# An audio tower on eight cores: frames loaded as whole rows by token tile, evictions split into 253 and 115 columns, program orders redone

**Trace summary.** One profiled execution on the slowest core, in us unless ns is written; L12 is line 12 of the kernel. 1 busy time (PEld: TensorE's weight loads), 2 busy tenths in 40 slices (PEclk: granted clock), 3 DMA queues, 4 the chain that ended last, 5 costly groups with the idle time before them and its releaser, 6 DMA issues.

```text
span 100.7 us, 1877 instructions; the slowest of 8 cores (96.6 to 100.7 us)
## 1 busy us (share of the span) xinstructions
PE 88.9 (88%) x646; PEld 64.2 (64%) x646; DVE 61.5 (61%) x146; ACT 58.2 (58%) x101; POOL 45.1 (45%) x59
## 2 busy tenths in 40 slices
PE   6996989149999999999999999998979999999940
PEld 3432567047886446637999996875568876577930
DVE  0008941907395189867499797987894946807410
ACT  3107803624394930959799999997969438282000
POOL 7900040805059532393961824777636052097000
PEclk9997559995899999999999999999999999999999
DMA  2767895599711989933991000599490000000341
GB/s 25 149 189 162 196 330 207 167 299 279 257 36 35 294 287 369 360 119 97 339 357 55 0 0 0 96 355 356 118 336 4 0 0 10 0 0 0 113 136 50
DMA packets 14215, 15.56 MB, mean 155 GB/s; under 512 B 985, under 2 KB 12415, under 8 KB 14206
## 3 DMA queue, kind: packets, MB, share of 16 engines
q1 hardware_dynamic: 13102, 13.35, 42.6%
q10 hardware_dynamic: 1104, 2.10, 8.3%
HBM read 14.69 MB, written 0.75 MB: 153 GB/s over the span
## 4 chain that ended last, share of the span: by engine, by line
PE 68%; DMA 14%; issue 7%; ACT 5%; SPq 2%; DVE 0%; ACTq 0%
PE acc L365 18%; PE acc L368 9%; PE s_bank L365 8%; DMA row_stage<-in_ffn_units 8%; DMA row_stage<-in_x_rows 7%; PE acc L470 5%; PE unit_bank L582 5%; PE s_bank L368 4%; PE acc L427 2%; PE o_bank L519 2%; ACT w_stage L724 2%; PE o_bank L365 2%; PE s_bank L590 2%; PE unit_bank L398 1%; PE o_bank L398 1%
## 5 line engine op out<-in xcount | busy, mean ns | idle before, releaser
L365 PE MATMUL acc<-weights,acts 128*115 128x512 f32 (+4 forms) x80 | 24.8, 417 | 0.0
L365 PEld LDWEIGHTS acc<-weights,acts 128*115 128x115 f32 (+3 forms) x80 | 14.9, 201 | 4.9 <-issue 1.9
L368 PE MATMUL acc<-weights,acts 128*115 128x512 f32 (+4 forms) x40 | 14.3, 406 | 0.0
L935 POOL TENSOR_TENSOR weights<-w_stage,weights 128x512 fp32r<-128x512 f32 x4 | 5.1, 1276 | 18.5 <-ACT weights L694 18.5
L956 POOL TENSOR_TENSOR qkv<-qkv,cos_all 128x506 f32<-128x506 f32 (+3 forms) x5 | 5.9, 1172 | 6.7 <-DVE swapped L1156 6.7
L368 PEld LDWEIGHTS acc<-weights,acts 128*115 128x115 f32 (+3 forms) x40 | 7.6, 195 | 1.9
L1109 DVE TENSOR_TENSOR weights<-w_stage,weights 128x512 fp32r<-128x512 f32 (+1 forms) x6 | 5.2, 859 | 5.2 <-ACT weights L694 5.2
L946 POOL TENSOR_TENSOR wqkv_lo<-wqkv_stage,wqkv_hi 128x1024 fp32r<-128x1024 f32 x3 | 7.4, 2454 | 1.7 <-ACT wqkv_hi L718 1.7
L694 ACT ACTIVATE weights<-w_stage 128x512 fp32r<-128x512 f32 x8 | 4.7, 620 | 4.3 <-DMA w_stage<-in_W 4.3
L724 ACT ACTIVATE w_stage<-w_stage 128x1024 f32<-128x1024 f32 x6 | 6.1, 1049 | 0.0
L724 ACT ACTIVATE unit_stage<-unit_stage 128x1024 f32<-128x1024 f32 x6 | 6.1, 1048 | 0.0
(11 more groups left out here) (176 smaller groups left out, 203.5 us busy)
## 6 DMA issues: line engine op xcount, KB each, us to landing
unit_stage<-in_ffn_units SPq DMA_DIRECT2D x3, 1024.0 KB, 9.6
w_stage<-in_ffn_units SPq DMA_DIRECT2D x3, 1024.0 KB, 7.5
row_stage<-in_ffn_units SPq DMA_DIRECT2D x2, 1024.0 KB, 10.2
w_stage<-in_W ACTq DMA_DIRECT2D x3, 512.0 KB, 10.7
wqkv_stage<-in_Wqkv SPq DMA_DIRECT2D x3, 512.0 KB, 9.0
w_stage<-in_Wo SPq DMA_DIRECT2D x1, 1024.0 KB, 12.7
w_stage<-in_W ACTq DMA_DIRECT2D x2, 256.0 KB, 5.5
row_stage<-in_x_rows SPq DMA_DIRECT2D x4, 128.0 KB
```

What stands on the lines that cost most here:

```text
L365: nc.tensor.matmul(bank, lhs, rhs, start=first and n == 0, stop=False)
L368: return nc.tensor.matmul(bank, lhs, rhs, start=False, stop=last)
L935: nc.gpsimd.tensor_tensor(w_lo[:, k, :], w_raw[:, k, :], w_hi[:, k, :].bitcast(F32), ALU.subtract).then_inc(w_lo_s[True], 1)
```

**Starting point.**

| what | value |
|---|---|
| time, median of 3 runs | 101.24 us (100.56 to 102.09) |
| the profiled execution: its time; span of its slowest core | 102.49 us; 100.7 us |
| PE (TensorE) busy | 88.9 us (88%), 646 multiplies |
| DVE (VectorE), ACT (ScalarE), POOL (GpSimd) busy | 61.5, 58.2, 45.1 us |
| moved by DMA | 15.56 MB, 14215 packets |
| chain that ended last | PE 68%, DMA 14%, issue 7%, ACT 5% of the span |

**Task.**

```python
x = x[:, :23 * 16, :].reshape(128, 23, 1024)        # 2944 tokens of 1024 features
h = layer_norm(x, g1, b1, 1e-6)
h = layer_norm(einsum("bpd,dh->bph", h, W) + b, g2, b2, 1e-6)      # W is 1024 x 512
h = h + attention(_layernorm(h))   # 512 wide, 16 heads, 4 key groups, rope, causal; Wq, Wk, Wv, Wo
soft = sigmoid(pweight) - sigmoid(nweight)          # 512 x 512 x 4 bits
weight = einsum("oin,n->oi", soft, exps * sigmoid(mask_weight)) * scale
h = h + (_layernorm(h) @ weight.T + bias)
```

**Change tried.** Frames come in three transfers, one for each tile, of whole 4 KB rows: tile 0 first on ScalarE's queue, tile 1 and tile 2 on SyncE's. W goes over both queues. A bank now takes two blocks of the early 253 tokens (x_turn 0 to 3), or four blocks of the late 115 (x_turn 4 and 5), and the high and low parts are written by one instruction for the early tokens and one for the late tokens of each block. The order of the lists is changed on all engines, in the later stages too; the multiplies are the same ones.

```diff
-X_GROUP, X_BANKS = 2, 3
+X_BANKS = 3
+X_PAIR, X_FOUR, X_AT = 2, 4, 2 * P
+X_TURNS = KX // X_PAIR + KX // X_FOUR
...
-            def load_frames(i, j):
+            def load_frames(j):
                 t, m = TILES[j]
-                cols = slice(i * X_GROUP * P, (i + 1) * X_GROUP * P)
-                sp.dma_start(x_rows[0:m, j, cols], x_rows_in[t:t + m, cols]).then_inc(x_here[i], 16)
+                sp.dma_start(x_rows[0:m, j, :], x_rows_in[t:t + m]).then_inc(x_here[j], 16)
...
-            load_frames(0, 1)
+            load_columns()
+            load_gates()
             load_row_vectors()
...
+            load_frames(1)
+            load_w(0)
+            load_w(2)
+            load_frames(2)
             load_wqkv(0)
             load_wqkv(1)
+            load_b()
+            load_tables()
             load_unit(0)
...
-            def x_turn(k):
+            def x_turn(n):
                 pe.wait_ge(ident_set, 1)
-                pe.wait_ge(x_here[k // X_GROUP], 16 * NT)
-                if k >= X_BANKS:
-                    pe.wait_ge(x_lo_s, k - X_BANKS + 1)
-                elif k == X_BANKS - 1:
+                if n >= X_BANKS:
+                    pe.wait_ge(x_lo_s[0], X_PAIR * (n - X_BANKS + 1))
+                elif n == X_BANKS - 1:
                     pe.wait_ge(rows_spread, len(ROWS))
-                for j, (t, m) in enumerate(TILES):
-                    mm = nc.tensor.transpose(x_bank[k % X_BANKS][:, t:t + m], x_rows[0:m, j, k * P:(k + 1) * P], ident[0:m, 0:m])
+                bank, pairs = x_bank[n % X_BANKS], KX // X_PAIR
+                blocks = range(n * X_PAIR, (n + 1) * X_PAIR) if n < pairs else range((n - pairs) * X_FOUR, (n - pairs + 1) * X_FOUR)
+                for j in (1, 0) if n < pairs else (NT - 1,):
+                    t, m = TILES[j]
+                    pe.wait_ge(x_here[j], 16)
+                    for i, k in enumerate(blocks):
+                        at = i * X_AT + t - LATE_TOK if n < pairs else i * P
+                        mm = nc.tensor.transpose(bank[:, at:at + m], x_rows[0:m, j, k * P:(k + 1) * P], ident[0:m, 0:m])
                 mm.then_inc(x_turned, 1)
...
             spread_rows()
             x_turn(0)
             x_turn(1)
+            x_turn(2)
             spread_f_bias()
-            x_turn(2)
-            x_product(2, 0)
+            x_product(0, 0)
             x_product(1, 0)
-            x_product(0, 0)
+            x_product(1, 1)
+            x_turn(3)
+            fold_turn(0)
             x_product(0, 1)
-            x_turn(3)
+            x_product(0, 2)
             x_turn(4)
...
+            unit_product(2)
+            scores(0)
             project_late(4)
             project_late(5)
-            scores(0)
-            unit_product(2)
-            unit_product(3)
             scores(1)
             project(5)
+            unit_product(3)
...
             def x_high(k):
                 act.wait_ge(columns_here, 16)
-                act.wait_ge(x_turned, k + 1)
-                nc.scalar.activation(x_hi[:, k, 0:TOK], x_bank[k % X_BANKS][:, 0:TOK], ACT.Copy, scale=extra[:, k, 0:1]).then_inc(x_hi_s, 1)
+                act.wait_ge(x_turned, k // X_PAIR + 1)
+                cols, bank = x_early(k)
+                nc.scalar.activation(x_hi[:, k, cols], bank, ACT.Copy, scale=extra[:, k, 0:1]).then_inc(x_hi_s[0], 1)
+
+            def x_high_late(k):
+                act.wait_ge(x_turned, KX // X_PAIR + k // X_FOUR + 1)
+                cols, bank = x_late(k)
+                nc.scalar.activation(x_hi[:, k, cols], bank, ACT.Copy, scale=extra[:, k, 0:1]).then_inc(x_hi_s[1], 1)
...
-            load_w(0)
+            load_frames(0)
             load_w(1)
-            extra_high()
-            load_w(2)
-            gate_tanhs()
-            w_high(0)
             load_w(3)
             load_w(4)
+            extra_high()
+            gate_tanhs()
...
             o_high(0)
-            spread_values(1)
```

More of the change, by code:

```diff
@@ L174, in audio_tower @@
         unit_total = [unit_bank[:, i * UNIT_OUT:(i + 1) * UNIT_OUT] for i in range(2)]
-        x_here = [sem(f"x_here{i}") for i in range(KX // X_GROUP)]
+        x_here = [sem(f"x_here{j}") for j in range(NT)]
         w_here = [sem(f"w_here{i}") for i in range(len(W_GROUPS))]
@@ L183, in audio_tower @@
             "columns_here", "gates_here", "b_here", "rows_here", "qkv_bias_here", "tables_here", "wo_here", "out_stored"))
-        (extra_hi_s, extra_lo_s, x_hi_s, x_lo_s, w_hi_s, y_acc) = map(sem, (
-            "extra_hi_s", "extra_lo_s", "x_hi_s", "x_lo_s", "w_hi_s", "y_acc"))
+        (extra_hi_s, extra_lo_s, w_hi_s, y_acc) = map(sem, ("extra_hi_s", "extra_lo_s", "w_hi_s", "y_acc"))
+        x_hi_s, x_lo_s = ([sem(f"{n}_early"), sem(f"{n}_late")] for n in ("x_hi", "x_lo"))
         w_lo_s = {False: sem("w_lo_dve"), True: sem("w_lo_pool")}
@@ L209, in audio_tower, with x_early, x_late @@
         unit_tanh, unit_acc, gate_sums_s, wf_lo_s = sem("unit_tanh"), sem("unit_acc"), sem("gate_sums_s"), sem("wf_lo_s")
+        def x_early(k):
+            return slice(LATE_TOK, TOK), x_bank[k // X_PAIR % X_BANKS][:, k % X_PAIR * X_AT:k % X_PAIR * X_AT + A_TOK]
+        def x_late(k):
+            n = KX // X_PAIR + k // X_FOUR
+            return slice(0, LATE_TOK), x_bank[n % X_BANKS][:, k % X_FOUR * P:k % X_FOUR * P + LATE_TOK]
         def group_of(k):
@@ L271, in _, with load_w @@
         def _(sp):
-            def load_frames(i, j):
+            def load_frames(j):
                 t, m = TILES[j]
-                cols = slice(i * X_GROUP * P, (i + 1) * X_GROUP * P)
-                sp.dma_start(x_rows[0:m, j, cols], x_rows_in[t:t + m, cols]).then_inc(x_here[i], 16)
+                sp.dma_start(x_rows[0:m, j, :], x_rows_in[t:t + m]).then_inc(x_here[j], 16)
+            def load_w(i):
+                at, n = W_GROUPS[i]
+                sp.dma_start(w_raw[:, at:at + n, :], W[at * P:(at + n) * P].rearrange("(k p) n -> p k n", p=P)).then_inc(w_here[i], 16)
             def load_wqkv(i):
@@ L283, in load_unit @@
                 elif u == 2:
-                    sp.wait_ge(x_turned, KX)
+                    sp.wait_ge(x_turned, X_TURNS)
                     sp.wait_ge(moments["x"], NT)
@@ L375, in x_product @@
                         pe.wait_ge(extra_lo_s, 1)
-                pe.wait_ge(x_hi_s, k + 1)
+                late = int(j == NT - 1)
+                pe.wait_ge(x_hi_s[late], k + 1)
                 w_split(pe, k)
                 high_products(acc[j][0:m, :], x_hi[:, k, t:t + m], (w_hi[:, k, :], w_lo[:, k, :]), k == 0)
-                pe.wait_ge(x_lo_s, k + 1)
+                pe.wait_ge(x_lo_s[late], k + 1)
                 mm = low_product(acc[j][0:m, :], x_lo[:, k, t:t + m], w_hi[:, k, :], j == 0 and k == KX - 1)
@@ L575, in unit_product @@
                 pe.wait_ge(gate_sums_s, PAIR)
-                pe.wait_ge(x_lo_s, KX)
+                pe.wait_ge(x_lo_s[0], KX)
                 if u >= 2:
@@ L616, in _ @@
             x_product(0, 7)
-            x_product(2, 1)
-            fold_turn(0)
+            x_product(1, 4)
             x_product(1, 5)
@@ L622, in _ @@
             x_product(1, 7)
+            x_product(2, 0)
             y_fold(1)
+            fold_turn(1)
+            x_product(2, 1)
             x_product(2, 2)
@@ L662, in _ @@
             wo_tile(0)
+            wo_tile(1)
             values(3)
-            wo_tile(1)
+            unit_product(6)
+            unit_product(7)
             wo_tile(2)
             f_turn(0)
-            unit_product(6)
-            unit_product(7)
+            f_turn(1)
             f_tile(0)
-            f_turn(1)
             f_turn(2)
@@ L704, in fold_out, with load_frames @@
                 nc.scalar.activation(fold_rows[FOLD_AT:FOLD_END, cols], s_bank[0][FOLD_AT:FOLD_END, cols], ACT.Copy).then_inc(fold_rows_s, 1)
+            def load_frames(j):
+                t, m = TILES[j]
+                act.dma_start(x_rows[0:m, j, :], x_rows_in[t:t + m]).then_inc(x_here[j], 16)
             def load_w(i):
@@ L832, in _ @@
             rows_out(2)
+            w_high(0)
             x_high(0)
+            w_high(1)
             x_high(1)
-            w_high(1)
+            x_high(2)
+            x_high(3)
+            x_high(4)
+            x_high(5)
             w_high(2)
             w_high(3)
[L838 to L841, removed]
             w_high(4)
+            x_high(6)
+            x_high(7)
             w_high(5)
-            x_high(5)
+            x_high_late(0)
+            x_high_late(1)
+            x_high_late(2)
+            x_high_late(3)
+            x_high_late(4)
             w_high(6)
             w_high(7)
-            x_high(6)
-            x_high(7)
+            fold_out(0)
             ffn_bias_out()
             wqkv_high(0)
+            x_high_late(5)
+            x_high_late(6)
             sums_out()
-            fold_out(0)
+            x_high_late(7)
             wqkv_high(1)
+            spread_mask()
```

(154 more changed lines are left out.)

28 lines of the change are left out of this document (3 added, 25 removed).

**Predicted.** TensorE was taken to bound the kernel nearly everywhere, with its waiting and slow clock before 28 us to win. 1 + 3 + 1.5 - 1 + 0.5 = 5 us, about 1 us kept by the middle: 97.3 us, range 94.3 to 100.4.

**Outcome.** The edit cost 6.1% of the run time.

The changed kernel is slower: 107.88 us median of 5 runs (106.74 to 108.54) against 101.28 us of 5 runs of the kernel before (100.56 to 102.09). The ratio is 1.0606, with a 95% interval of 1.052 to 1.0691.

A forecast was written before the change was run, and what follows sets the result against it.

The forecast's parts named there:

- 3 of the 3.56 us go: Token product, TensorE's wait after four products: later blocks of W land ahead of use, removing 3 of 3.56 us.
- The first product near 13 us: Kernel start: both early tiles land by about 8.5 us, two W blocks by 11 us; first product 1 us earlier.
- the 1.5 us of slow clock: Token product behind the gap: without it the clock need not fall, worth 2.2 us; 1.5 us counted, first products start cold.
- Stalls of 1 us for the split evictions: Early stage: eight more evictions on ScalarE, at most 8 x 0.64 us against 8.4 us slack; 1 us taken off.
- 0.5 us gained in the later stages: From 62 to 74 us, TensorE idle 1.26 us: earlier unit_product(2) and moved head work give back 0.5 us.
- 1 us of the sum kept by the busy middle: From 62 to 74 us, ScalarE and VectorE each at 90%: this may keep about 1 us of the 5 us.
- The way to the other side: Start: frames and W land at 12 us or more, products 3 us later, evictions stall TensorE; 102 us; slower given 0.11.

**Why the prediction was wrong.**

The forecast was 97.3 us, 4 us faster; the kernel became 6.6 us slower.

**Main cause of the outcome.** Cores, always in neighbouring pairs, drop to a granted TensorE clock of 0.81 at about 41 us and keep it to the end of the kernel. From the last folding of the token product to the end, the four such cores of the profiled run need 64.1 us and the other four 56.7 us. Over the five runs such cores span 105.6 us in the median, the others 97.6 us. It happened in 5 of 5 runs of the changed kernel, and in 3 of 26 of the kernel before. The values in the multiplies have a part in it: with x replaced by zeros in the token product, at the same sizes and in the same order, no core fell in 10 runs and the kernel took 100.7 us, while the changed kernel with only its row vectors loaded first, timed beside it, fell in 6 of 6.

**The step that failed: the closed gap counted as pure gain.** The forecast booked the gap of 3.56 us as waste (its "3 of the 3.56 us go"), and the sum had no term for a lower clock on a TensorE that works on. What the runs showed in its place is the 7.4 us of the 0.81 clock. That it was the gap that had kept the clock up is likely, and not shown:

- The changed early stage alone has the unbroken product too, and its cores fell at the same point (41 to 42 us in its trace), but only in 2 of 4 runs. The changed later orders alone fell in 2 of 10.
- With a pause of 3.75 us put into the product none of 4 runs fell, and with one of 4.6 to 7.8 us none of another 4. These eight were made on another chip; the changed kernel without a pause was not run there, and the kernel before did not fall there in 7 runs either.
- In the trace of before, core 2 has no gap in its product. It was at 0.81 from 29 to 32 us, came back to 1.00 while TensorE went on, and fell again for some 7 us from 51 us on. Core 6, with a gap of 0.34 us, was never at 0.81.

The Trainium skill has this as a third level of the clock, in "TensorE: Matmul & The Clock Gate", section "Seeing it yourself": a peak-current limiter takes a die to 13/16 of the clock when three of its cores run dense multiplies, holds it while the load lasts, and is not tripped by zeros. This case's traces agree on the level (0.81) and on its staying to the end in the changed kernel. The zeros agree as well (none of ten runs fell), though here they were only in the token product's x. The traces differ on the reach: in the profiled run after, cores 0 and 1 were at 0.81 while cores 2 and 3, of the same die and just as busy, kept 1.00. They differ on the holding too: in the kernel before, core 0 was back at 1.00 after 7 us though TensorE stayed 96% busy (36.46 of 38 us). Here the measurements decide: pairs, not in every run, and not always to the end.

**"The first product near 13 us."** It starts at 17.5 to 18.9 us. The step added up the bytes of frames and W against the rate of the queues and left out the order of the small transfers and of the lists. The row vectors, moved from second place on the SyncE queue, ahead of most of the frames, to third place behind two other small transfers, landed at 9.00 us (core 2; its broadcasts start at 9.14 us, those of the eight cores at 8.9 to 10.3 us) and held the first transposes; three broadcasts and twelve transposes were then done at a clock near 0.5. With the row vectors issued first the start came at 16.5 to 18.3 us, held by the gates' landing at 9.58 us and what VectorE does with them first, with the frames close behind: TensorE waited 2.4 to 4.1 us for them. The frames were a step too early as well: tile 1 landed 9.6 us after its issue at 2.12 us, at about 11.7 us, where the sum had 8.5 us.

**The gap itself, and the 1.5 us of slow clock.** In the token product these steps did what was forecast: no gap on any core, and products of 0.70 to 0.72 us from the second on. But the slowest core's gap is not every core's: the eight had from none to 3.75 us. And the later start took all of it back: the token product ends at 40.6 us in the median of the cores, 40.0 us before. The changed early stage alone, with the later orders of before, gives undisturbed cores of 98.8 us, against 97.9 us before.

**Stalls of 1 us for the split evictions.** The sum took off 1 us for eight more evictions on ScalarE. The stalls did not come: from 18 to 41 us TensorE is busy for 23.00 of 23 us on core 1.

**0.5 us gained in the later stages, and 1 us of the sum kept by the busy middle.** Under-sized: behind the token product an undisturbed core is 1.3 us faster than one of before (56.7 against 58.1 us). The changed later orders alone, with the early stage of before, gave a ratio of 0.9986 (0.9911 to 1.0061) and 57.7 us behind the product, so most of that gain comes only with the changed early stage.

**The way to the other side.** The forecast's rival for a slower kernel had the products 3 us late and 102 us. The late start was right in direction (4 to 5 us) though not by late frames alone; on its own it would have left the time near 101 us, as the kernel with zeros for x, which starts as late, took 100.7 us. The 0.81 clock was in no rival, though 7 us of it stood in the trace of before, on cores 0 to 3, and not on the slowest core.

**What to carry to other kernels.**

On a kernel that loads TensorE on all eight cores, denser work may be paid back in clock: look at the granted clock of every core in the trace before counting idle time as gain, and weigh a pause against it by measurement, with and without the pause on the same chip (here a pause of 3.75 us cost the median core 6.1 us, the 0.81 clock cost 7.4 us on some cores). When transfers are reordered, follow each small one to the first instruction that waits for it, in every engine's list: transfers of 6 KB and 7 KB held this start ahead of the frames.

**What the hardware showed beside this.**

The cores at 0.81 always were pairs of neighbours (0 and 1, 2 and 3, 4 and 5, 6 and 7), which pairs changed from run to run, and once at 0.81 in the profiled run of the changed kernel they stayed there for 60 us and more. In the kernel before, the clock came back after 3 us on cores 2 and 3, and after some 7 us on cores 0 to 3, with TensorE busy throughout. That a transfer of 6 KB that was issued at 1.67 us takes 7.3 us to land while frames and W move beside it was not expected either; issued first, it let its broadcasts start at 5.6 to 6.4 us. Why the changed kernel fell to 0.81 in every run while its early stage alone did so in two of four, whether it was the missing gap that let it fall, and what sets which pairs fall, stays open.
